# Decoder layer with a delta-rule attention: the second gate product is placed between the two substitution joins

**Profiler page.** How to read it: one execution, slowest core, us unless ns; L and a number is a source line. 1 busy time by engine, 2 the same in 40 slices (tenths; PEclk the granted TensorE clock), 3 DMA queues, 4 the chain that set the end, 5 groups by cost and what they waited for, 6 DMA issues and landing times.

```text
span 597.9 us, 15569 instructions
## 1 busy us (share of the span) xinstructions
PE 552.3 (92%) x6516; PEld 375.6 (63%) x6516; DVE 458.7 (77%) x1087; ACT 365.6 (61%) x651; POOL 40.7 (7%) x74
## 2 busy tenths in 40 slices
PE   8798889999999999999999999999998699767997
PEld 5446347576657666766676667667756688555646
DVE  5778888797888878887888788878794624799663
ACT  2785775694669466946685668566854145477351
POOL 6341000100010001000100100010000000100000
PEclk9989999999999999999999999999998699977999
DMA  6001111102110200021002101210022400000002
GB/s 167 2 7 43 23 37 50 25 10 39 42 23 11 70 11 22 14 67 12 21 15 67 12 20 17 65 21 11 2 44 47 137 8 3 9 1 1 1 0 71
DMA packets 49702, 18.65 MB, mean 31 GB/s; under 512 B 39100, under 2 KB 48352, under 8 KB 49632
## 3 DMA queue, kind: packets, MB, share of 16 engines
q1 hardware_dynamic: 49632, 17.66, 12.3%
HBM read 14.49 MB, written 3.15 MB: 29 GB/s over the span
## 4 chain that ended last, share of the span: by engine, by line
PE 73%; DVE 10%; ACT 9%; issue 3%; SPq 2%; DMA 1%; POOL 0%; DVEq 0%; ACTq 0%
PE bank L1439 17%; PE bank L1488 7%; DVE acc L979 5%; PE bank L1611 4%; PE bank L1607 4%; PE bank L1797 4%; PE bank L1491 3%; PE bank L1385 3%; PE bank L1569 3%; PE bank L1623 3%; PE bank L1617 2%; PE bank L1485 2%; PE bank L1619 2%; PE bank L1621 2%; PE bank L1859 2%
## 5 line engine op out<-in xcount | busy, mean ns | idle before, releaser
L979 DVE SCALAR_TENSOR_TENSOR acc<-bank,cw,acc 128x508 f32<-128x508 f32 (+2 forms) x240 | 176.5, 739 | 42.7 <-ACT acc L621 38.2
L1439 PE MATMUL bank<-xnT,wq 128*128 128x512 f32 x320 | 154.7, 610 | 12.4 <-DVE acc L979 11.5
L1439 PEld LDWEIGHTS bank<-xnT,wq 128*128 128x128 f32 x320 | 56.6, 191 | 72.1 <-issue 45.2
L621 ACT ACTIVATE acc<-bank,cw 128x512 f32<-128x512 f32 x80 | 55.4, 693 | 49.6 <-PE bank L1439 40.6
L1488 PE MATMUL bank<-kq 128*128 128x384 f32 x128 | 50.9, 497 | 0.0
L1012 DVE SCALAR_TENSOR_TENSOR AM<-bank,rb,DT 128x384 f32<-128x384 f32 x64 | 38.1, 607 | 1.8 <-PE bank L1488 1.5
L563 POOL TENSOR_TENSOR Yc<-T 128x256 f32<-128x256 f32 x7 | 4.3, 613 | 399.7 <-PE bank L1584 399.7
L638 ACT ACTIVATE vT<-acc 128x512 f32<-128x512 f32 x16 | 10.9, 679 | 33.3 <-DVE acc L979 33.2
L1078 DVE SCALAR_TENSOR_TENSOR xres<-bank,f,xres 128x256 f32<-128x256 f32 x56 | 23.7, 476 | 8.5 <-PE bank L1611 8.3
L1037 DVE TENSOR_TENSOR tmp<-Yl,Bl 128x15 f32<-128x15 f32 (+7 forms) x120 | 24.2, 201 | 6.9 <-DMA Bl<-blocks 4.8
L1491 PEld LDWEIGHTS bank<-kq 128*128 128x128 f32 x128 | 22.1, 190 | 10.4 <-issue 3.1
(11 more groups left out here) (323 smaller groups left out, 1134.7 us busy)
## 6 DMA issues: line engine op xcount, KB each, us to landing
wq<-in_w_qkv SPq DMA_DIRECT2D x8, 640.0 KB, 4.1
blocks<-AM SPq DMA_DIRECT2D x128, 8.0 KB, 1.5
xres<-in_x SPq DMA_DIRECT2D x2, 512.0 KB, 4.5
Yl<-in_y_init SPq DMA_DIRECT2D x8, 128.0 KB, 2.6
Bl<-blocks SPq DMA_DIRECT2D x8, 128.0 KB, 2.0
wg<-in_w_gate SPq DMA_DIRECT2D x8, 128.0 KB, 2.1
solved<-Yl SPq DMA_DIRECT2D x8, 128.0 KB, 1.7
Yc<-solved SPq DMA_DIRECT2D x64, 16.0 KB, 2.0
```

The lines of the kernel that those rows point to most:

```text
L621: a(acc[:, u % RING, :, :], bank[6 + u % 2][:, :].rearrange("p (b l) -> p b l", b=4), ACT.Copy, scale=cw[:, t, 3:4]).then_inc(s_tap.next(f ...
L979: stt(w, ps[:, :, 0:L - s], cw[:, t, 3 - s:4 - s], w, ALU.mult, ALU.add).then_inc(s_cv.next(f"u{u}_{s}"), 1)
L1439: ins = mm(bank[6 + u % 2][:, :], wq[:, cc, t, :], xnT[:, cc, 512 * half:512 * half + 512], start=cc == 0, stop=cc == KC - 1)
```

**Old kernel.**

| | before |
|---|---|
| device time, median of 3 | 597.89 us (597.41 to 602.8) |
| the profiled execution's own time | 599.72 us |
| its span in the profile | 597.9 us |
| TensorE matmul busy | 552.3 us, 92% |
| VectorE busy | 458.7 us, 77% |
| ScalarE busy | 365.6 us, 61% |
| mean granted TensorE clock | 0.974 |
| shares of the chain that ended last | PE 73%, DVE 10%, ACT 9%, issue 3%, SPq 2%, DMA 1% |

**Reference program.**

```python
q, k, v = silu(conv(x @ W.T)) ...          # per head, 128 wide; k and v have 2 steps per token
beta, g = 2*sigmoid(x @ Wb.T), -exp(A_log)*softplus(x @ Wa.T + dt_bias)
def step(state, inp):                       # 256 steps per batch and head
    q_t, k_t, v_t, g_t, b_t = inp
    state = state * exp(g_t)
    v_new = (v_t - k_t @ state) * b_t
    state = state + outer(k_t, v_new)
    return state, q_t @ state
o = scan(step)
gg = x @ Wg.T                               # the gate product
o = o * rsqrt(mean(o*o) + eps) * o_norm_w * silu(gg)
x = x + o.reshape(B, L, H*128) @ Wo.T
```

**Patch.**

`ga1` and `ta` change places in the ring (so `ta` takes the bank of `wo2'` and `ga1` that of `wo3'`), in TensorE's order and in ScalarE's. In phase 6 `ga1` stood ahead of unit `9` and now stands behind `9` and `ta`. Phase 7 keeps its orders, and SyncE's program is unchanged.

```diff
-SOLVE = ([("ga0", "S"), ("ga1", "S"), ("ta", "S"), ("tb", "V"), ("lt", "S"), ...
+SOLVE = ([("ga0", "S"), ("ta", "S"), ("ga1", "S"), ("tb", "V"), ("lt", "S"), ...
 SCALAR_ORDER
-... rt' -6 +9 -7 -8 ga0 ga1 -9 ta nr yd
+... rt' -6 +9 -7 -8 ga0 ta ga1 -9 nr yd
 TENSOR_ORDER
-... wo2' wo3' ga0 e1_3 e2_1 e1_4 ga1 ta e1_5 e2_2 e1_6 tb e1_7 e2_3 lt vt0 vt1 vt2 vt3
+... wo2' wo3' ga0 e1_3 e2_1 e1_4 ta ga1 e1_5 e2_2 e1_6 tb e1_7 e2_3 lt vt0 vt1 vt2 vt3
 NEXT_SCALAR_ORDER
-... -6 -7 ga0 nr ga1 +9 -8 ta -9 yd
+... -6 -7 ga0 nr +9 -8 ta ga1 -9 yd
 NEXT_TENSOR_ORDER
-... e1_7 e2_3 ga1 9 ta tb vt0 vt1 vt2 vt3
+... e1_7 e2_3 9 ta ga1 tb vt0 vt1 vt2 vt3
```

More of the change, by code:

```diff
@@ L65 @@
         + [(n, "V") for i in range(4) for n in (f"e1_{2 * i}", f"e1_{2 * i + 1}", f"e2_{i}")] + [(f"vt{i}", "V") for i in range(4)])
-SOLVE = ([("ga0", "S"), ("ga1", "S"), ("ta", "S"), ("tb", "V"), ("lt", "S"), ("ly", "V"), ("mt0", "S"), ("mt1", "S"), ("my0", "V"), ("my1", "V")]
+SOLVE = ([("ga0", "S"), ("ta", "S"), ("ga1", "S"), ("tb", "V"), ("lt", "S"), ("ly", "V"), ("mt0", "S"), ("mt1", "S"), ("my0", "V"), ("my1", "V")]
          + [("w1_0", "S"), ("w1_1", "S"), ("r2_0", "V"), ("r2_1", "V"), ("w2_0", "S"), ("w2_1", "S")]
@@ L78 @@
 SCALAR_ORDER = ("lt' +0 +1 -0 +2 mt0' mt1' -1 +3 -2 dt0 w1_0' +4 dt1 w1_1' dt2 +5 -3 w2_0' -4 w2_1' +6 -5 sq0' q0 "
-                "sq1' q1 rs' +7 cs +8 rt' -6 +9 -7 -8 ga0 ga1 -9 ta nr yd").split()
+                "sq1' q1 rs' +7 cs +8 rt' -6 +9 -7 -8 ga0 ta ga1 -9 nr yd").split()
 VECTOR_ORDER = ("u u u u u u ly' u u u u s s u s s my0' my1' s s s s u s s s s u u u s s r2_0' s s r2_1' s s u u s s "
@@ L83 @@
                 "xa u e1_3 u u u e2_1 e1_4 e1_5 e2_2 rq e1_6 tb xc e1_7 e2_3 vt0 vt1 vt2 vt3").split()
-TENSOR_ORDER = ("0 1 ly' 2 3 dt0 mt' dt1 4 my' dt2 w1_0' w1_1' r2_0' 5 r2_1' 6 w2_0' w2_1' o0' o1' 7 sa' rs' ca "
-                "cs 8 rn' nrm e1_0 e1_1 wo0' 9 e2_0 wo1' e1_2 wo2' wo3' ga0 e1_3 e2_1 e1_4 ga1 ta e1_5 e2_2 e1_6 tb "
-                "e1_7 e2_3 lt vt0 vt1 vt2 vt3").split()
+TENSOR_ORDER = ("0 1 ly' 2 3 dt0 mt' dt1 4 my' dt2 w1_0' w1_1' r2_0' 5 r2_1' 6 w2_0' w2_1' o0' o1' 7 sa' rs' ca cs 8 "
+                "rn' nrm e1_0 e1_1 wo0' 9 e2_0 wo1' e1_2 wo2' wo3' ga0 e1_3 e2_1 e1_4 ta ga1 e1_5 e2_2 e1_6 tb e1_7 "
+                "e2_3 lt vt0 vt1 vt2 vt3").split()
 E_STEPS = " ".join(f"e1_{2 * i} e1_{2 * i + 1} e2_{i}" for i in range(4))
@@ L97 @@
 NEXT_SCALAR_ORDER = ("lt' +0 -0 +1 +2 mt0' mt1' -1 w1_0' w1_1' +3 dt0 dt1 w2_0' +4 -2 w2_1' sq0' +5 -3 sq1' -4 rs' q0 +6 "
-                "-5 rt' q1 +7 dt2 cs +8 -6 -7 ga0 nr ga1 +9 -8 ta -9 yd").split()
+                "-5 rt' q1 +7 dt2 cs +8 -6 -7 ga0 nr +9 -8 ta ga1 -9 yd").split()
 LAST_SCALAR_ORDER = ("lt' mt0' mt1' w1_0' w1_1' w2_0' w2_1' sq0' sq1' ga0 ta0 ga1 ta1 rs' yd0 lt0 lt1 xd0 yd1 mt0 xd1 rt' "
@@ L106 @@
                 "rf1 m0 wa1 wb1 u0 n1").split()
-NEXT_TENSOR_ORDER = ("0 ly' 1 2 mt' dt0 dt1 my' 3 w1_0' w1_1' r2_0' r2_1' 4 w2_0' 5 w2_1' o0' o1' dt2 sa' rs' 6 rn' "
-                "wo0' ca wo1' 7 wo2' cs wo3' ga0 nrm e1_0 e1_1 8 e2_0 e1_2 e1_3 e2_1 e1_4 e1_5 e2_2 e1_6 e1_7 e2_3 "
-                "ga1 9 ta tb vt0 vt1 vt2 vt3").split()
+NEXT_TENSOR_ORDER = ("0 ly' 1 2 mt' dt0 dt1 my' 3 w1_0' w1_1' r2_0' r2_1' 4 w2_0' 5 w2_1' o0' o1' dt2 sa' rs' 6 rn' wo0' "
+                "ca wo1' 7 wo2' cs wo3' ga0 nrm e1_0 e1_1 8 e2_0 e1_2 e1_3 e2_1 e1_4 e1_5 e2_2 e1_6 e1_7 e2_3 9 ta "
+                "ga1 tb vt0 vt1 vt2 vt3").split()
 LAST_TENSOR_ORDER = ("lt' ga1 ly' ga0 mt' my' w1_0' w1_1' r2_0' r2_1' w2_0' w2_1' o0' o1' sa' ta0 ta1 rs' tb0 rn' "
```

**Effect.** Change in run time: +0.92%.

| | before | after |
|---|---|---|
| device time, median of 9 | 597.89 us (596.21 to 602.8) | 605.12 us (602.1 to 605.54) |
| ratio to before | 1 | 1.0092 (95% interval 1.0064 to 1.012) |
| the profiled execution's own time | 599.72 us | 602.69 us |
| its span | 597.9 us | 600.9 us |
| mean granted TensorE clock in it | 0.974 | 0.972 |

The ratio compares the means of nine executions each, 598.89 and 604.35 us, and is worth 5.5 us on 597.89 (3.8 to 7.2); the two medians are 7.2 us apart. All ratios in this document leave out the executions, five in all, that ran in the chip's slower state. The two profiled executions are only 3.0 us apart, since that of after is one of its faster ones, so the profiles show where time went, and the ratios how much.

The account below looks back on a forecast made before the run. Phase 6's wait chain was taken to bound it: gate product, SyncE's load, 16 stores, read back, VectorE's last-head solve. The sum was 597.9 + 3.3 + 0.4 = 601.6 us, range 600.0 to 603.8.

Parts of the forecast that it names:

- main step: Phase 6: the gate product ends at about 450.1 instead of 446.8, so SyncE's stores and the last head start 3.3 us later.
- 0.4 us for phases 0 to 5: ScalarE has the gate's silu ahead of the norms and the second join's eviction; 0.4 us allowed for all these phases.
- The doubt about the stores' own queueing: SyncE's stores: if part of their 10 us is queueing, the 3.3 us are absorbed and time stays 598 us; no separate chance.
- An earlier first join therefore frees nobody there: Phases 0 to 5: TensorE has no gap and VectorE waits only 0.18 us for the second join's product, so no gain.
- a delay of the norms of at most 0.2 us a phase: ScalarE, phases 0 to 5: the gate's silu may delay the norms and the second join's eviction by 0 to 0.2 us.
- TensorE to work without a gap around both joins: TensorE, phases 0 to 5: it was taken to work without a gap around both joins; no size given.
- The clock: TensorE's longer idle stretch may cost some granted clock behind it; no separate size or chance, but the range reaches further up.

**Why the prediction was right in its main step and short in its size.**

The forecast was 601.6 us, slower by 3.7 us: 3.3 us for a later release of SyncE and 0.4 us for phases 0 to 5. The measured ratio of 1.0092 makes 603.4 us of the 597.89 before, slower by 5.5 us. By the runs below about 4.3 us are the release and 1.2 us the rest. The direction and the main step held; both terms were too small.

**The main cause, as forecast.** SyncE may store the last head's blocks for its solve only after `ga1` of phase 6 is filled, and the change puts unit 9 and the first join ahead of `ga1`. The forecast had the release 3.3 us later. In the traces it is 5.1 us later, 1.5 us of which were there ahead of the moved steps, so 3.7 us; the join and the gate product took 1.4 and 1.9 us after the transpose instead of the 1.26 and 1.73 that were summed. The cause is shown by three runs. With only SyncE's wait moved from `ga1` to `ta` in the kernel before, and no engine's order touched, the release came 2.9 us later and the kernel took 2.9 us more. With the stores taken out from behind that wait, the changed kernel took 7.2 us less; the unchanged one took 2.9 us less. The difference between the two kernels shrank from 5.5 to 1.2 us, so about 4.3 of the 5.5 us are the release, with some 3 us of doubt. The late read back holds up the last head's solve and, through VectorE's fixed order, the join to 128 of the head before it, for which TensorE waited 6.5 us instead of 2.9.

**The doubt about the stores' own queueing was partly right.** The forecast named as its strongest counter-case that queueing of the stores might absorb the delay. Some of it was absorbed: the 16 stores held the queue for 8.84 us instead of 10.14 us, and the read back came 2.1 us later net, not 3.7. In a second profile of the changed kernel they took 9.20 us and in the run with only the moved wait 10.99 us, so these stalls vary from one execution to the next, and none of them may be counted on.

**The step that failed: the 0.4 us for phases 0 to 5, from "An earlier first join therefore frees nobody there" and a delay of the norms of at most 0.2 us a phase.** The route was named, its size was wrong. ScalarE now waits 1.51 us for `ga1`'s silu (0.5 us before, in phases 1 to 5) with the norms' root behind it; VectorE waits 0.77 to 0.79 us for the root instead of 0.19 us, its second eviction comes later, and TensorE waits 0.49 us ahead of the join to 64 in each of six phases, 2.9 us in all, which it hadn't done before. With the root and the last silu of the projection put ahead of `ga1`'s silu these waits were gone and the kernel was 4.7 us faster, 3.2 us faster where the stores had been freed too (0.9919 against 0.9972).

The forecast also took TensorE to work without a gap around both joins. Before, it stood still near there, with nothing named that it waited for, as at the start of the join to 64 in phase 3:

```profile
276.51 0.18 PE L1576 MATMUL bank<-Xc,AM 32*32 32x32 f32 x1 [0.59 <-issue]
```

There are six such gaps of 0.2 to 0.7 us from phase 1 to the start of phase 6, 2.8 us in all, most of them in runs of very short matmuls, and one of 1.5 us late in phase 6. The profile of the changed kernel, with its waits of 0.49 us, has none above 0.1 us in phases 0 to 5. With the norms first the waits are gone and some of the gaps are back, 0.48 and 0.43 us in the join to 64 of phases 3 and 4 (0.21 and 0.21 us with the stores freed too). So waits and gaps replace one another in part.

**Why a fault of that size is hard to see in the profiles.** From the start of phase 1's unit 3 to that of phase 5's, the profiled execution of before took 233.6 us, with 1.8 us of gaps and no such wait, and that of after 233.0 us, with 2.0 us of waits and no such gap. With the norms first it was 231.8 us, and 231.3 us with the stores freed too. The loss and the gain nearly cancel, and only undoing the suspected loss shows it. Without its waits the new order is thus about 2 us shorter than the old one over these four phases, of which 0.9 to 1.4 us are gaps that are smaller; what the rest is was not found. The whole kernels say the same: with both its costs removed, the new order was at 0.9919 where the old one with freed stores was at 0.9952, about 2 us better, though the two intervals (0.9899 to 0.994 and 0.9918 to 0.9987) overlap and the two were timed on different chips. So 4.3 for the release plus 3.2 for the norms less 2.0 that the order gives add up to 5.5 us. That sum is one path through the measured ratios, with 2 to 3 us of doubt on each step, and not an independent check.

**The clock, for which the forecast stretched its range upwards to 603.8 us.** TensorE was hardly busy for 8 us instead of 4 us ahead of the join to 128 of the head before the last and then worked at the 1.2 GHz level (granted clock 0.50); 476 to 482 us was granted 0.71 against 0.93 before. Yet TensorE's work from that join to the head's first output matmul (`o'`) took 13.6 us after and 13.8 us before, so in this pair the clock added nothing. That 603.4 us lies inside the range is therefore luck in part: what filled its upper end was a release that cost more than summed and the waits of phases 0 to 5, not the clock. The clock is a part of what the freed stores give: the same work took 11.0 us in both versions of the changed kernel with freed stores (stores alone, and stores with the norms first), at a granted clock of 1.00, about 2.5 us less. The low clock isn't gone from those kernels: with both edits 0.72 was granted from 476 to 482 us.

**What stays open.** The spread of the times: five of the nine executions of the changed kernel lay within 605.1 to 605.5 us, all at a mean granted clock of 0.969, and four within 602.1 to 603.8 us, at 0.969 to 0.974. The profiled one is of the lower group, and what the upper group does differently no trace here shows. Among the executions of one kernel the time falls as the mean granted clock rises, by about 0.5 us for each 0.001 over the 33 executions of before timed on one chip, and by about 0.35 us over the six of the kernel with both edits. That kernel had 0.977 on average, the changed one without the edits 0.971; by these two rates an estimate of 2 to 3 of the 10.4 us between them goes with the clock. That is a correlation and not an experiment, and the other comparisons of freed stores carry such a part too. The gaps of TensorE without a named wait were seen and not caused on purpose; that they come from feeding it many short instructions is only argued. The run with the norms first timed 4.7 us under the changed kernel, while its profile has phases 1 to 4 only 1.2 us shorter (231.8 against 233.0 us); the rest of that gain wasn't traced. Nor was that of the release: 4.3 us by the ratios, 2.1 us at the read back in the profiles.

**What to carry to other kernels.**

Before a step is moved in one engine's order, look for every wait on its semaphore, above all on queues that aren't in the diff: here SyncE used "the gate product is filled" as the signal for work that needed it only in one small part, and freeing the other part gave the unchanged kernel 2.9 us, more than the new order did at its best (about 2 us). And read what stands behind the moved step in each in-order engine: a short instruction whose input comes late blocks the independent ones behind it. When a swap seems to change nothing in a stretch, undo its suspected cost in a run of its own, because a loss and a gain of the same size look like nothing.

**What the runs showed that was not expected.**

- The same 16 stores of 8 KB held SyncE's queue for 8.84, 9.20, 9.72, 9.79, 10.14, 10.71 and 10.99 us in seven profiled executions; most issues took 0.43 us, and two or three of each set took 1.0 to 1.9 us.
- A join that doesn't need the late blocks waited 6.5 us for them all the same, because VectorE's order has six steps of the next head's solve ahead of the eviction that it needs.
- Silu and root alternate on ScalarE at 1.28 us a switch, and it costs nothing where ScalarE would have been idle: with the norms first, both loads fit between two waits.
- The changed kernel with stores freed and norms first kept TensorE's full clock from 452 to 476 us (and was granted 0.72 from 476 to 482). Its six executions lay within 593.49 to 595.74 us, a narrower spread than any other kernel here, though it was also run the fewest times.
- The same work of TensorE, from the join to 128 to the first output matmul of the head before the last, took 13.6 to 13.8 us where it ran largely at the 1.2 GHz level and 11.0 us at full clock. The slower two had an idle stretch of TensorE of 4 and 8 us ahead of it, and the kernel before paid this price already.
